# Item 0's first eight turns beside its last sixteen maxima, eight turns with four maxima each in the first step, key moves of 401 columns

### What is the reference?

```python
def _L0_xattn_ref(hidden_states, memory_tokens, memory_mask, norm_w, wq, wk, wv, wo, wg):
    x = rmsnorm(hidden_states, norm_w)
    q = (x @ wq.T).reshape(B, L, NH, HD)
    k = (memory_tokens @ wk.T).reshape(B, M, NH, HD)
    v = (memory_tokens @ wv.T).reshape(B, M, NH, HD)
    attn = jnp.einsum('blhd,bmhd->bhlm', q, k) * scale
    attn = jnp.where(memory_mask[:, None, None, :], attn, -jnp.inf)
    attn = jnp.nan_to_num(jax.nn.softmax(attn, axis=-1), nan=0.0)
    out = jnp.einsum('bhlm,bmhd->blhd', attn, v).reshape(B, L, C) @ wo.T
    return jax.nn.sigmoid(x @ wg.T) * out
def _L0_ffn_ref(x, W1, b1, W2, b2, s_act1, s_act2):
    # W1, b1, W2, b2 and the activations are rounded to their 4-bit (biases 32-bit) grids
    h = jnp.einsum('bsd,fd->bsf', x_q, W1_q) + b1_q
    h_q = fake_quant(jax.nn.relu(h), s2, UNSIGNED_MIN, UNSIGNED_MAX)
    return jnp.einsum('bsf,df->bsd', h_q, W2_q) + b2_q
x = x + jnp.tanh(g_xattn[0]) * _L0_xattn_ref(_layernorm(x, axis=-1), ctx_2048, mask_BxS2_bk0, ...)
x = x + jnp.tanh(g_ffn[0]) * _L0_ffn_ref(_layernorm(x, axis=-1), ...)
```

### Which lines change?

Start-up makes 24 of item 0's maxima; then come turns 0 to 7 of item 0 with one maximum each, and the first step keeps turns 8 to 15, with four of item 1's maxima in each and the projections at other turns. VectorE's list of item 1's maxima is reordered to suit: the constants come after maximum 22 in place of 17. SyncE moves item 1's second half ahead of item 0's second maxima rows, and loads item 2's context after that. The key moves carry 401 columns in place of 512; VectorE fills the columns beyond them with zeros once in each of the two key tiles. The loop is the same, but for the removed `finish` cases.

```diff
+H_TURNS = B_TURNS // 2
...
-        kp = sb("kp", [P, 3, 2, KP], BF16)
+        kp = sb("kp", [P, 3, 2, CH], BF16)
...
-                eng.dma_start(kst[p][HD * r:HD * (r + 1), 8 * e:8 * e + 8, :], kp[:, part, e]).then_inc(kst_in[e], 16)
+                eng.dma_start(kst[p][HD * r:HD * (r + 1), 8 * e:8 * e + 8, 0:CH], kp[:, part, e]).then_inc(kst_in[e], 16)
...  SyncE
             moves(1, 1, 0)
             move_max(0, 0, 0)
-            sp.wait_ge(filled["k1"], 2)
+            moves(1, 1, 1)
+            move_max(0, 0, 1)
             load_ctx(2, 0)
-            step(0, 0, finish=False)
+            load_x(3)
+            sp.wait_ge(filled["k1"], 3)
+            load_ctx(3, 1)
+            moves(2, 0, 0)
+            move_max(1, 1, 0)
...  GpSimd
-            make(nc.gpsimd.memset(kp[:, :, :, CH:], 0.0), pad_done)
...  ScalarE
             maximum_rows(0, 0)
+            for u in range(H_TURNS):
+                probabilities(0, u, False)
             maximum_rows(0, 1)
-            step(0, 0, finish=False)
+            probabilities(0, 8, False)
+            shrink(0, 0)
+            v_rows(1, 1, 0)
+            probabilities(0, 9, False)
+            x_transposed(2, 0)
+            probabilities(0, 10, False)
+            q_high(2)
+            probabilities(0, 11, False)
+            q_middle(2)
+            v_rows(1, 1, 2)
+            probabilities(0, 12, False)
+            k_high(2, 0)
+            probabilities(0, 13, False)
+            k_middle(2, 0)
+            k_high(2, 1)
+            probabilities(0, 14, False)
+            k_middle(2, 1)
+            gate_tanh(1, 1)
+            probabilities(0, 15, False)
+            maximum_rows(1, 0)
+            o_copy(0)
+            maximum_rows(1, 1)
...  VectorE
+            nc.vector.memset(kst[0][0:ROW_MASK, :, CH:], 0.0).then_inc(pad_done, 1)
             q_rest(0)
+            nc.vector.memset(kst[1][0:ROW_MASK, :, CH:], 0.0).then_inc(pad_done, 1)
...
-            maxima(1, 0, 7)
+            maxima(1, 0, 12)
             q_rest(2)
-            maxima(1, 7, 14)
-            k_rest(2, 0)
-            maxima(1, 14, 15)
-            k_rest(2, 1)
-            maxima(1, 15, 16)
+            maxima(1, 12, 16)
             new_maximum(1, 0)
             maximum_parts(1, 0)
-            maxima(1, 16, 18)
+            maxima(1, 16, 19)
+            k_rest(2, 0)
+            maxima(1, 19, 23)
+            k_rest(2, 1)
...
-            maxima(1, 18, 32)
+            maxima(1, 23, 32)
...  TensorE
             m_transposed(0, 0, gate_done, 1)
-            scores_for_maxima(0, 0, HALF + 4, A_TURNS)
+            scores_for_maxima(0, 0, HALF + 4, HALF + 8)
+            for u in range(H_TURNS):
+                scores(0, 0, u, 0, False)
+                scores(0, 0, u, 1, False)
+                scores_for_maxima(0, 0, HALF + 8 + u, HALF + 9 + u)
+                if u > 0:
+                    values(0, 0, u - 1)
             m_transposed(0, 1, mp_done[0], 1)
-            step(0, 0, finish=False)
+
+            def begin_turn(u):
+                w = 4 * (u - H_TURNS)
+                scores(0, 0, u, 0, False)
+                scores_for_maxima(1, 1, w, w + 1)
+                scores(0, 0, u, 1, False)
+                scores_for_maxima(1, 1, w + 1, w + 2)
+
+            def third(u):
+                w = 4 * (u - H_TURNS) + 2
+                scores_for_maxima(1, 1, w, w + 1)
+
+            def end_turn(u):
+                w = 4 * (u - H_TURNS) + 3
+                values(0, 0, u - 1)
+                scores_for_maxima(1, 1, w, w + 1)
+
+            begin_turn(8)
+            v_rows(1, 1, 0, mp_done[1], 1, lambda: third(8))
+            end_turn(8)
+            begin_turn(9)
+            x_transposed(2, v_done, KT + 2)
+            third(9)
+            end_turn(9)
+            begin_turn(10)
+            q_heads(2, 0, lambda: third(10))
+            end_turn(10)
+            begin_turn(11)
+            v_rows(1, 1, 2, qr_done, 3, lambda: third(11))
+            end_turn(11)
+            begin_turn(12)
+            k_heads(2, 0, 0, v_done, KT * 2)
+            third(12)
+            end_turn(12)
+            begin_turn(13)
+            k_heads(2, 0, 1, kr_done, 5)
+            third(13)
+            end_turn(13)
+            begin_turn(14)
+            gate_rows(1, 1, kr_done, 6, lambda: third(14))
+            end_turn(14)
+            begin_turn(15)
+            m_transposed(1, 0, gate_done, 2)
+            third(15)
+            end_turn(15)
+            values(0, 0, B_TURNS - 1)
+            m_transposed(1, 1, mp_done[0], 2)
```

More of the change, by code:

```diff
@@ L324, in moves @@
                 sp.wait_ge(km_done, 2 * n + e + 1)
-                sp.wait_ge(pad_done, 1)
+                sp.wait_ge(pad_done, 2)
                 move_keys(sp, p, e)
@@ L336, in load_residual, with step @@
                 sp.dma_start(xres[:], rows_of(x, b)).then_inc(xres_in, 16)
-            def step(i, p, ahead=True, finish=True):
+            def step(i, p, ahead=True):
                 n, m, f = i + 1, i + 2, i - 1
@@ L342, in step @@
                 move_max(i, p, 1)
-                if finish:
-                    load_residual(f)
+                load_residual(f)
                 if ahead:
@@ L460, in low_parts @@
                     after(pool, kst_in[o], n * MOVES)
-                    nc.gpsimd.tensor_tensor(kp[:, 2, o, 0:CH], kr[:, o], kp[:, 1, o, 0:CH], ALU.subtract).then_inc(kl_done, 1)
+                    nc.gpsimd.tensor_tensor(kp[:, 2, o], kr[:, o], kp[:, 1, o], ALU.subtract).then_inc(kl_done, 1)
             def hold():
@@ L555, in k_high @@
                 after(sc, kst_in[o], n * MOVES)
-                nc.scalar.activation(kp[:, 0, o, 0:CH], fbank[:, 0:CH], ACT.Copy).then_inc(kh_done, 1)
+                nc.scalar.activation(kp[:, 0, o], fbank[:, 0:CH], ACT.Copy).then_inc(kh_done, 1)
             def k_middle(n, o):
                 sc.wait_ge(kr_done, 2 * n + o + 1)
-                nc.scalar.activation(kp[:, 1, o, 0:CH], kr[:, o], ACT.Copy).then_inc(km_done, 1)
+                nc.scalar.activation(kp[:, 1, o], kr[:, o], ACT.Copy).then_inc(km_done, 1)
             def v_rows(n, p, t):
@@ L645, in step @@
                             v_rows(n, 1 - p, 2)
-                    if finish and u == 3:
+                    if u == 3:
                         attn_transposed(f)
@@ L658, in step @@
                             maximum_rows(n, 0)
-                    if finish:
-                        if u == 9 and ahead:
+                        if u == 9:
                             xq_transposed(f)
-                        if 10 <= u < 10 + F_TURNS and ahead:
+                        if 10 <= u < 10 + F_TURNS:
                             hidden(f, u - 10, ebank)
@@ L678, in _ @@
             sc.wait_ge(km_done, 1)
-            sc.wait_ge(pad_done, 1)
+            sc.wait_ge(pad_done, 2)
             move_keys(sc, 0, 0)
@@ L765, in k_rest @@
                 after(dve, kl_done, 2 * n)
-                tt(kr[:, o], fbank[:, 0:CH], kp[:, 0, o, 0:CH], ALU.subtract).then_inc(kr_done, 1)
+                tt(kr[:, o], fbank[:, 0:CH], kp[:, 0, o], ALU.subtract).then_inc(kr_done, 1)
             def maxima(n, first, last):
@@ L1218, in step @@
                             m_transposed(n, 0, gate_done, n + 1)
[L1219 to L1226, removed]
+                    if 1 <= u <= QT:
+                        o_transposed(f, u - 1, out_done, fin(f))
+                    if u == 3:
+                        attn_transposed(f)
+                    if u == 4:
+                        o_projected(f, middle=middle)
+                    if ahead:
                         if u == 9:
@@ L1232, in step @@
                             ffn_rows(f)
-                    if u not in (0, 2, 3, 7) and not (finish and u == 4):
+                    if u not in (0, 2, 3, 4, 7):
                         middle()
```

### Where does the old version spend its time?

One profiled execution on the slowest core, in us unless ns is written; L12 is line 12 of the kernel. 1 busy time (PEld: TensorE's weight loads), 2 busy tenths in 40 slices (PEclk: granted clock), 3 DMA queues, 4 the chain that ended last, 5 costly groups with the idle time before them and its releaser, 6 DMA issues.

```text
span 260.6 us, 4544 instructions
## 1 busy us (share of the span) xinstructions
PE 198.4 (76%) x1336; PEld 108.4 (42%) x1336; DVE 155.9 (60%) x363; ACT 123.4 (47%) x247; POOL 54.6 (21%) x74
## 2 busy tenths in 40 slices
PE   0462876786999839799969998995999899870731
PEld 0330543422654413375535556652555454350520
DVE  4423376779654985766756786765768744057251
ACT  2131123111656605766435966555397759860320
POOL 5741500400691100103041002112300213001010
PEclk9999779875899977999988999999799999997777
DMA  6669994374903290173418205530650011000011
GB/s 198 226 243 135 146 162 72 80 107 124 123 10 97 62 123 3 30 128 70 105 32 130 26 23 145 101 106 7 126 57 0 34 52 43 0 4 1 0 40 42
DMA packets 19551, 20.91 MB, mean 80 GB/s; under 512 B 2444, under 2 KB 16678, under 8 KB 19270
## 3 DMA queue, kind: packets, MB, share of 16 engines
q1 hardware_dynamic: 17910, 16.55, 33.5%
q0 software_dynamic: 752, 3.28, 3.4%
q10 hardware_dynamic: 864, 0.79, 2.4%
HBM read 8.83 MB, written 1.07 MB: 38 GB/s over the span
## 4 chain that ended last, share of the span: by engine, by line
PE 57%; DVE 19%; issue 8%; ACT 4%; POOL 4%; DMA 3%; SPq 2%; ACTq 0%; DVEq 0%; POOLq 0%
PE oacc L1120 11%; PE abank L1093 9%; PE bpair L1108 8%; PE fbank L1042 5%; PE fbank L1061 5%; DVE mx L773 4%; PE fbank L1071 4%; PE ebank L1178 3%; DMA xs<-x_dram 3%; PE fbank L1050 2%; PE ebank L1151 2%; PE ebank L1170 2%; DVE kr L766 2%; DVE hf L729 1%; PE fbank L1031 1%
## 5 line engine op out<-in xcount | busy, mean ns | idle before, releaser
L773 DVE TENSOR_REDUCE mx<-abank 128x1 f32<-128x401 f32 x128 | 71.4, 572 | 28.0 <-PE abank L1093 27.3
L599 ACT ACTIVATE pT<-bpair 128x512 f32<-128x512 f32 x112 | 60.8, 594 | 29.0 <-PE bpair L1108 28.6
L1093 PE MATMUL abank<-kst,qst 97*128 97x401 bf16 x128 | 46.0, 365 | 8.8 <-DVE mx L773 7.3
L1120 PE MATMUL oacc<-pT,vaug 128*32 128x256 f32 x512 | 42.1, 401 | 1.0 <-ACT pT L599 1.0
L1108 PE MATMUL bpair<-qst,kst 100*128 100x256 bf16 x224 | 35.1, 280 | 1.1 <-issue 1.1
L1093 PEld LDWEIGHTS abank<-kst,qst 97*128 97x128 bf16 x128 | 12.8, 100 | 37.8 <-DVE mx L773 19.2
L1108 PEld LDWEIGHTS bpair<-qst,kst 100*128 100x128 bf16 x224 | 21.3, 99 | 10.3 <-ACT pT L599 2.5
L1061 PE MATMUL fbank<-wa,cT 128*128 128x256 f32 (+1 forms) x64 | 19.0, 429 | 7.1 <-DVE kr L766 5.4
L408 POOL TENSOR_TENSOR rs<-rs,minus_half 128x2 f32<-128x2 f32 x6 | 4.3, 716 | 76.1 <-DVE rs L729 76.1
L1050 PE MATMUL fbank<-cT,wa 128*128 128x401 f32 x40 | 15.7, 514 | 4.5 <-DVE kr L766 2.2
L1120 PEld LDWEIGHTS oacc<-pT,vaug 128*32 128x32 f32 x512 | 10.7, 110 | 19.9 <-ACT pT L599 10.4
(11 more groups left out here) (160 smaller groups left out, 254.1 us busy)
## 6 DMA issues: line engine op xcount, KB each, us to landing
kst<-kp SPq DMA_DIRECT2D x48, 128.0 KB, 4.4
qst<-qp SPq DMA_DIRECT2D x54, 64.0 KB, 2.6
cT<-ctxT_dram SPq DMA_DIRECT2D x6, 401.0 KB, 3.3
xs<-x_dram SPq DMA_DIRECT2D x6, 256.0 KB, 3.5
w1f<-w1T_dram POOLq DMA_DIRECT2D x1, 1024.0 KB, 5.1
w2f<-w2T_dram POOLq DMA_DIRECT2D x1, 1024.0 KB, 7.1
xres<-x_dram SPq DMA_DIRECT2D x4, 256.0 KB, 2.5
out_dram<-osb POOLq DMA_DIRECT2D x4, 256.0 KB, 2.4
```

What stands on the lines that cost most here:

```text
L599: nc.scalar.activation(pT[:, u % 2, half * 512:(half + 1) * 512], bank, ACT.Exp).then_inc(p_done, 1)
L773: nc.vector.tensor_reduce(mx[:, t * HEADS + h:t * HEADS + h + 1], abank[w % 2][:, 0:CH], AX.X, ALU.max).then_inc(mx_done, 1)
L1093: mm(abank[w % 2][:, 0:CH], qst[p][0:ROWS_A, h, t * P:(t + 1) * P], kst[p][0:ROWS_A, h, 0:CH], start=True, stop=True).then_inc(a_filled, 1)
L1120: last = mm(oacc[32 * s:32 * s + VW, g * TOK:(g + 1) * TOK], vaug[p][:, t, 4 * g + s], pT[:, u % 2, s * TOK:(s + 1) * TOK], start=(t == 0) ...
```

### What were the times without the change?

| what | us |
|---|---|
| median of 3 runs | 264.06 (263.35 to 265.22) |
| profiled execution, its own time | 262.2 |
| its span | 260.6 |
| PE busy | 198.4 (76%) |
| DVE busy | 155.9 (60%) |
| ACT busy | 123.4 (47%) |
| POOL busy | 54.6 (21%) |

### What happened to the run time?

Slower: a run takes 3.4% more time than it did.

| | before | changed |
|---|---|---|
| median, us | 263.71 (260.64 to 265.22, 4 runs) | 271.69 (270.35 to 272.1, 4 runs) |
| ratio | | 1.0337, 95% interval 1.0254 to 1.0419 |
| profiled execution, its own time | 262.2 | 270.35 |
| its span | 260.6 | 268.7 |
| PE busy | 198.4 (76%) | 201.8 (75%) |

The account below looks back on a forecast made before the run. All terms were put on TensorE's path: +3 for early turns against the first step, +1.2 constants, +1 last transpose, -0.7 key moves, +4.5 us on 264.06. Predicted 268.5 us, range 262.5 to 273.

Parts of the forecast that it names:

- Early turns for paced maxima: Start-up, 55.06 to 64.19 us: 9.1 us replaced by maxima, a wait, eight turns and second rows' trip, 20.4 us, 11.3 more.
- Eight turns taken from the first step: First step: eight turns' scores and values, about 0.45 and 0.58 us each, come off, 8 x 1.03 = 8.2 us.
- Constants: First step, ahead of the gate rows: chain starts behind second key remainder, 6 us of TensorE standing, 1.2 more.
- Wait at the end of the step: End of the first step: last maxima end right there, so the wait for the last transpose adds about 1 us.
- Key moves: Start-up: moves of 401 columns cut a fifth of key bytes and may bring item 1's rows 0.7 us sooner.
- The way to the other side: Early turns at 1.2 us, other work hiding most second-rows and constants waits: 259.5 us; chance of over 1% faster 0.2.

### Why was the prediction right in its direction and short by nearly half of the size?

The forecast was 268.5 us (262.5 to 273), slower; 271.69 us were measured. It said +4.5 us, and it was +8.0.

The main cause, shown: the new order made TensorE stand. Between the first transpose of maxima rows and the loop it ran the same 289 matmuls, was busy 45.24 us before and 45.34 us after, and stood 9.57 and 17.46 us. The largest new piece is the round trip of item 0's second maxima rows, 1.52 + 2.75 us of standing between turns 7 and 8, because the last maximum of the item was put into the turn right ahead of the one that needs all of them. With item 0's last eight maxima put two to a turn, so that this trip ran under turns 6 and 7, the kernel took 265.42 us, 1.0133 times the kernel before in place of 1.0337. So this one wait and the half clock behind it are 5.4 of the 8.0 us or so.

By the profiles, the forecast's 3.5 us too few are made up of 0.4 in the early turns, 1.5 in what leaves the first step, 0.8 in the constants and 1.6 behind the loop's start, less 0.8 of a better start.

- **Early turns for paced maxima: right in sum.** The forecast put 20.4 us where 9.1 had been: 2.4 for four maxima, 1 of waiting, 12 for eight turns, 5 for the trip. Measured: 4.55 us from the same point, 53.58 us, to turn 0 at 58.13, 11.70 for the turns, 4.61 for the trip, 20.9 in all. The wait for the first maxima rows was mis-sized, 2.54 us for 1; shorter maxima, turns and trip offset most of it.
- **Eight turns taken from the first step: mis-sized.** The forecast was 8 x 1.03 = 8.2 us off, less 1 for a wait at the end of the step, 7.2 net. Without the constants' standing the step went from 45.42 - 4.83 = 40.59 to 41.69 - 6.79 = 34.90 us, 5.7 off. Of the missing 1.5 us, some 0.6 are the values matmuls of turn 7: each turn's values run one turn late, so only seven turns' values left the step (72 of item 0's values matmuls remain there of 128, not 64). Another 0.8 are small waits among the denser turns: 0.89 us of standing outside the constants and the end of the step, for 0.07 before. The half clock adds little. It fell on other work, such as the gate rows at 1.91 and 1.89 us for 1.13 and 1.03; but an estimate from the same work at full clock in other stretches and runs gives 1.3 + 2.6 us for it in the old step and 2.1 + 2.0 in the new one.
- **Constants: right in kind, mis-sized.** 6 us of standing were forecast, 6.79 came (4.83 before), 2.0 more in place of 1.2. And the wait hid another. With the constants moved to item 0's last maxima, and nothing else changed, only 2.1 us were gained by the medians (ratio 1.0259, 1.0183 to 1.0335, which overlaps the changed kernel's 1.0254 to 1.0419), since 5.78 us of waiting for item 1's first maxima rows came up at the start of the loop: SyncE issued thirteen moves, 8.4 us of issuing, ahead of them, only after item 2's second keys. That hidden wait was not in the prediction at all. It did not add to the measured time, as it lay under the constants. With the two edits together, the maxima two to a turn and the constants early, it still held the kernel at 263.07 us, and with SyncE's moves put ahead of the context load as well it fell to 259.14.
- **Wait at the end of the step: right.** 1 us more was forecast. Ahead of the loop TensorE stood 1.51 + 1.02 us for 0.45 + 1.06 before, 1.0 more.
- **Key moves: the gain is not shown.** 0.7 us were to be gained. In its profile the changed kernel reached the first transpose of maxima rows 1.47 us sooner, but with the moves and fills alone in the kernel before it was reached 1.0 us later (55.81 for 54.80 us), the moves landed in 4.3 us for 4.4, and the ratio was 1.0022 (0.9981 to 1.0062).
- **Behind the loop's start: missed.** 152.57 us for 150.99, put at nothing by the forecast. The same work up to the loop's second group of scores took 4.20 us for 2.53, which is the whole difference: the value rows there took 1.91 us at half clock for 1.03, behind 1.51 and 1.02 us of standing.

The Trainium skill, "TensorE: Matmul & The Clock Gate", section "What's actually happening", says the clock rests at half and activity raises it to full. The trace agrees: the granted clock was 0.85 of full over the eight early turns, 0.56 in the 4.9 us behind the 4.61 us gap, and 1.00 after them.

The way to the other side that was named (early turns at 1.2 us, waits hidden by other work, 259.5 us) did not occur: the turns took 1.46 us, and nothing stood in TensorE's list to hide the waits. Once the waits were hidden by hand, the time was 259.14 us; that the two figures are so near is luck, since the early turns were no faster.

What stays open: with three waits removed (the second maxima rows, the constants, item 1's first rows) the new schedule (0.9851, interval 0.9744 to 0.9958) is not told apart from the old one with only its constants spread among item 1's maxima (0.9884, 0.9839 to 0.9929), so whether filling the start-up gains anything by itself is not settled.

### What carries over to other kernels?

Compare the busy time of the same instructions before and after: if it is equal, at the same mean clock, look for waits. When work is pulled forward to fill a pause, the last piece of a group whose result travels (reduction, transpose, copy, move: 4.6 us here) must end that long before its first reader, or the pause only moves. And take out a wait only with a look at every queue that was emptying under it; here 13 issues in one list were the next one.

### What did the runs show of the hardware?

- **Issuing a set of moves takes microseconds.** In the changed kernel SyncE's moves took 0.63 us each to issue and the rows of maxima 0.80, so a set of thirteen kept the queue busy for 8.4 us.
- **A small move waits behind larger ones.** The move of 12 KB was waited for until 2.3 us after its issue began (72.13 to 74.44 us) where SyncE had issued nothing for 6.5 us. Issued right behind six moves of keys the same move was waited for until 3.5 us after (54.60 to 58.13), and 4.3 us in the run with the constants early (111.23 to 115.49). The Trainium skill, "DMA: Bandwidth & Descriptors", section "Anatomy of one DMA — SWDGE (gpsimd) path", has a fixed part of about 2.0 us for the other way of issuing; this move, from SyncE, came to much the same where nothing was ahead of it.
- **A fifth fewer bytes hardly changed the landing of these moves.** 100.2 and 128.0 KB landed in 4.3 and 4.4 us with nothing else changed.
- **GpSimd holds up VectorE operations with two inputs in SBUF.** In the kernel before with its constants spread, multiplications of two columns, 0.16 us each where GpSimd rested, took 1.09 and 1.66 us and ended within 0.01 us of GpSimd's 1.9 us operations. A reduction from a PSUM bank, wholly beside the first of those, kept its 0.57 us, and a multiplication of one column by a constant took 0.14 us beside another. The Trainium skill, "SBUF — State Buffer", section "SBUF: two separate sides", has an exclusive lock on a port pair that a VectorE operation with two SBUF inputs and a GpSimd one that reads SBUF both need; the trace agrees. So this chain of constants was cheap only where GpSimd rested.
